# The small edge products of a graph network's first layer, partly in four 32-row tiles

**Profiler page.** One profiled execution on the slowest core, in us unless ns is written; L12 is line 12 of the kernel. 1 busy time (PEld: TensorE's weight loads), 2 busy tenths in 40 slices (PEclk: granted clock), 3 DMA queues, 4 the chain that ended last, 5 costly groups with the idle time before them and its releaser, 6 DMA issues.

```text
span 1537.9 us, 34102 instructions
## 1 busy us (share of the span) xinstructions
PE 1521.3 (99%) x7768; PEld 1294.0 (84%) x7768; DVE 1380.1 (90%) x3583; ACT 1334.3 (87%) x2162; POOL 941.2 (61%) x567
## 2 busy tenths in 40 slices
PE   9999999999999999999999999999999999999996
PEld 8998888888888888888888888888888888888885
DVE  6666899999999999999999999999999999899997
ACT  3337899999999999999999999999999999999997
POOL 5337788778878877887887787878887400000003
PEclk9999999999999999999999999999999999999998
DMA  9964355555555545555554555555555433333332
GB/s 299 339 185 83 57 96 98 93 100 93 99 94 100 96 94 95 101 94 96 94 99 93 100 93 99 94 99 92 100 94 99 89 92 83 90 83 92 82 83 81
DMA packets 339212, 163.16 MB, mean 106 GB/s; under 512 B 273410, under 2 KB 306400, under 8 KB 339180
## 3 DMA queue, kind: packets, MB, share of 16 engines
q1 hardware_dynamic: 172780, 152.28, 36.8%
q0 software_dynamic: 166400, 10.51, 13.4%
HBM read 81.66 MB, written 80.19 MB: 105 GB/s over the span
## 4 chain that ended last, share of the span: by engine, by line
PE 98%; DVE 1%; ACT 0%; issue 0%; POOL 0%; DVEq 0%; ACTq 0%; POOLq 0%
PE bank L675 12%; PE bank L676 12%; PE bank L677 12%; PE l_both L647 6%; PE l_both L639 6%; PE l_both L648 6%; PE bank L660 6%; PE l_both L640 6%; PE bank L659 6%; PE l_both L641 6%; PE bank L661 6%; PE bank L688 6%; PE bank L588 5%; PE bank L722 3%; PE l_both L564 1%; PE bank L564 1%
## 5 line engine op out<-in xcount | busy, mean ns | idle before, releaser
L519 POOL DMA_INDIRECT node_sums<-sums_out,rows_out x400 | 846.5, 2116 | 219.6 <-issue 213.9
L1086 DVE TENSOR_TENSOR h_lo<-h,h_hi 128x500 fp32r<-128x500 f32 x400 | 269.6, 689 | 54.9 <-ACT h_hi L819 53.3
L675 PE MATMUL bank<-h_hi,w_hi 128*128 128x500 f32 x800 | 311.2, 389 | 0.0
L676 PE MATMUL bank<-h_lo,w_hi 128*128 128x500 f32 x800 | 311.2, 389 | 0.0
L677 PE MATMUL bank<-h_hi,w_lo 128*128 128x500 f32 x800 | 310.6, 388 | 0.0
L814 ACT ACTIVATE h<-bank,b_col 128x500 f32<-128x500 f32 x400 | 269.7, 674 | 39.2 <-PE bank L677 34.3
L1159 DVE TENSOR_TENSOR h_lo<-h,h_hi 128x1000 fp32r<-128x1000 f32 x200 | 241.1, 1206 | 26.9 <-ACT h_hi L860 22.3
L819 ACT ACTIVATE h_hi<-h 128x500 fp32r<-128x500 f32 x400 | 249.3, 623 | 17.9 <-ACT h L814 4.2
L851 ACT ACTIVATE h<-l_both 128x1000 f32<-128x1000 f32 x200 | 201.3, 1007 | 56.2 <-PE l_both L648 48.6
L860 ACT ACTIVATE h_hi<-h 128x1000 fp32r<-128x1000 f32 x200 | 207.2, 1036 | 2.6
L1130 DVE TENSOR_SCALAR out_rows<-y_rows,mean,rstd 125x128 f32<-125x128 f32 x573 | 203.3, 413 | 0.0
(11 more groups left out here) (126 smaller groups left out, 2871.5 us busy)
## 6 DMA issues: line engine op xcount, KB each, us to landing
x_in<-xT SPq DMA_DIRECT2D x200, 250.0 KB, 4.8
out<-out_rows SPq DMA_DIRECT2D x192, 250.0 KB
node_sums<-out_rows SPq DMA_DIRECT2D x30, 625.0 KB, 8.5
agg_in<-node_sums SPq DMA_DIRECT2D x200, 93.8 KB
edges<-edge_rows SPq DMA_DIRECT2D x50, 196.0 KB, 6.0
node_sums<-sums_out,rows_out POOLq DMA_INDIRECT x400, 4.7
out<-y_rows SPq DMA_DIRECT2D x8, 240.0 KB
yT<-target_rows SPq DMA_DIRECT2D x2, 195.3 KB
```

Source lines behind the costliest of these rows:

```text
L519: nc.gpsimd.indirect_dma_start(table, bass.IndirectOffsetOnAxis(ap=rows_out[:, b, u:u + 1], axis=0), sums_out[:, b, u, :], None, bounds_ch ...
L675: nc.tensor.matmul(o, w2_hi[:, t, cols], h1_hi[:, d, t, :], start=(t == 0), stop=False)
L676: nc.tensor.matmul(o, w2_hi[:, t, cols], h1_lo[:, d, t, :], start=False, stop=False)
L1086: nc.vector.tensor_tensor(h2_lo[:, d, m, :], h2[:, m, :], h2_hi[:, d, m, :].bitcast(F32), ALU.subtract).then_inc(h2_lo_ready, 1)
```

**Old kernel.**

- time, median of 3: 1539.64 us
- profiled execution: its own time, span: 1539.69 us, 1537.9 us
- TensorE busy: 1521.3 us (99% of the span), granted clock 0.997
- weight loads busy (beside the matmuls): 1294.0 us (84%)
- VectorE busy: 1380.1 us (90%)
- ScalarE busy: 1334.3 us (87%)
- GpSimd busy: 941.2 us (61%)
- share of TensorE in the chain that ended last: 98%

**Computes.**

```python
agg_edge = segment_sum(edge_attr, dst, num_segments=100000)     # 100000 x 48
collected = concatenate([x, agg_edge], axis=1)                  # 100000 x 176
h = silu(collected @ W1 + b1)
h = silu(h @ W2 + b2)
new_u = x + h @ W3 + b3
out = layernorm(x + new_u)
```

**Patch.** For a pair of groups, the product of the rest of the edge weights with the high sums leaves the full matmuls. The first 32 of the 48 rows go into four matmuls of 32 rows, one in each quarter of the array's rows (two groups times two halves), each with a PSUM bank of its own, placed once per pair in the even step. The other 16 rows are held in 16 more rows of the full tile, so that one full matmul per half and group is left. For that the edge tile grows to 128 rows, the sums are loaded a second time in part (64 B per node), and two DMAs per pair copy 32 high rows of each group into another tile, `agg_rest`. Layer 1 now has four banks (two groups); layer 3 and the transposed result share one bank, so that each waits for the reader of the other. The edge sums are turned and split one step earlier, the residual addition and half of the rest of `h2` move in VectorE's order, ScalarE's copy of the result goes between two operations of `h2`, and four matmuls in the first step that only kept the engine awake go. The weights of the edge part come from the host in the new layout and are split on GpSimd.

```diff
-        aggT = sb("aggT", [AGG_ROWS, 2, GROUP], F32R)
+        aggT = sb("aggT", [128, 2, GROUP], F32R)
+        agg_rest = sb("agg_rest", [128, GROUP], F32R)
...
-        l1_ps, l2_ps = bank[0:2], bank[2:4]
-        l3_ps, yT_ps, aggT_ps = bank[4], bank[5], bank[6]
+        l1_ps, l2_ps = (bank[0:2], bank[2:4]), bank[4:6]
+        l3_ps, yT_ps, aggT_ps = bank[6], bank[6], bank[7]
...
+        def edge_rows_of(d):
+            return (d * TURN_ROWS, TURN_ROWS - d * TURN_ROWS)
...
 # SyncE, step(s)
+                if s.has(2) and s.slot(2, 2) == 1:
+                    sp.wait_ge(agg_hi_ready, s.done(2))
+                    if s.has(0):
+                        sp.wait_ge(rest_done, s.pairs(0))
+                    for d in range(2):
+                        at = edge_rows_of(d)[0]
+                        sp.dma_start(agg_rest[at + TILE_ROWS:at + 2 * TILE_ROWS, :].bitcast(F32),
+                                     aggT[at:at + TILE_ROWS, d, :].bitcast(F32)).then_inc(rest_copied, 16)
...
-                    sp.dma_start(agg_in[:, s.slot(4, AGG_RING) // 2, :, at:at + EDGE_DIM],
-                                 table[bass.ds(s.first_node(4), GROUP), :]
-                                 .rearrange("(p j) c -> p j c", j=NODES_J))\
-                        .then_inc(agg_landed[s.slot(4, AGG_RING)], 16)
+                    rows = table[bass.ds(s.first_node(5), GROUP), :].rearrange("(p j) c -> p j c", j=NODES_J)
+                    to = agg_in[0:NODES_P, s.slot(5, AGG_RING) // 2, :, at:at + TURN_ROWS]
+                    sp.dma_start(to[:, :, 0:EDGE_DIM], rows).then_inc(agg_landed[s.slot(5, AGG_RING)], 16)
+                    sp.dma_start(to[:, :, EDGE_DIM:], rows[:, :, TILE_ROWS:]).then_inc(agg_landed[s.slot(5, AGG_RING)], 16)
...
 # TensorE
             def layer_1_edges(s, m):
                 d = s.off % 2
-                nc.tensor.matmul(o, w1e_hi[:, cols], aggT[:, d, :], start=False, stop=False)
-                nc.tensor.matmul(o, w1e_lo[:, cols], aggT[:, d, :], start=False, stop=True).then_inc(l1_done, 1)
+                nc.tensor.matmul(l1_ps[d][m][:, 0:GROUP], w1e[:, d, m * 128:(m + 1) * 128], aggT[:, d, :],
+                                 start=False, stop=True).then_inc(l1_done, 1)
+
+            def layer_1_rest(s):
+                pe.wait_ge(rest_copied, s.landed(0, 2, per=32))
+                for d in range(2):
+                    for m in range(HALVES):
+                        k = 2 * d + m
+                        rows = slice(k * TILE_ROWS, (k + 1) * TILE_ROWS)
+                        moving = aggT[rows, d, :] if m == 0 else agg_rest[rows, :]
+                        last = nc.tensor.matmul(l1_ps[d][m][:, 0:GROUP], w1e_rest[rows, m * 128:(m + 1) * 128], moving,
+                                                start=(d == 1), stop=False)
+                last.then_inc(rest_done, 1)
 
             def layer_3(s, at=None):
...
-                    if at is None and s.has(-3):
+                    if at is None and s.has(-4):
+                        pe.wait_ge(y_rows_ready, s.done(-4))
+                    elif at is None and s.has(-3):
                         pe.wait_ge(yT_ready, s.done(-3))
...
 # turn_y
-                    pe.wait_ge(yT_ready, s.done(-3))
+                    pe.wait_ge(yT_ready, s.done(-2 if s.has(0) else -3))
...
 # step(s): even steps run both halves of layer_1_nodes, then layer_1_rest, then the edges
+                    if even:
+                        if s.has(-1):
+                            pe.wait_ge(h1_ready, s.done(-1))
+                        for m in range(HALVES):
+                            layer_1_nodes(s, m)
+                        layer_1_rest(s)
+                    for m in range(HALVES):
+                        if not even:
+                            layer_1_nodes(s, m)
+                        if m == 0:
+                            pe.wait_ge(aggT_ready, s.done(0))
+                        layer_1_edges(s, m)
...
 # VectorE, step(s)
+                        if j == STATS_FIRST:
+                            split_h2(late, 1)
...
+                add_x(s)
+                if s.has(2) and (s.in_loop or s.group(2) >= HOISTED):
+                    agg_rest_of(s)
...
-                add_x(s)
+                if s.has(-1):
+                    split_h2(s, 0)
                 norm_part(8, None)
-                if s.has(-1):
-                    for m in range(HALVES):
-                        split_h2(s, m)
```

More of the change, by code:

```diff
@@ L47 @@
 TURN_ROWS = 64
-AGG_ROWS = TURN_ROWS + EDGE_DIM
-LOW, HIGH = slice(0, EDGE_DIM), slice(TURN_ROWS, AGG_ROWS)
+TILE_ROWS = 32
+TWICE = EDGE_DIM - TILE_ROWS
+assert EDGE_DIM + TWICE == TURN_ROWS
 RING = 8
@@ L76 @@
 HOISTED = 2
-AWAKE = 4
+STATS_FIRST = 2
 LO_ROWS = 64
@@ L110, in slot, with landed @@
         return (self.off + k) % ring
-    def landed(self, k, ring=RING):
-        return self.ring_no * (16 * RING // ring) + 16 * ((self.off + k) // ring + 1)
+    def landed(self, k, ring=RING, per=16):
+        return self.ring_no * (per * RING // ring) + per * ((self.off + k) // ring + 1)
     def group(self, k):
@@ L121, in first_node, with build_gnn @@
         return self.ring_no * (-RING * GROUP) + (self.groups - 1 - self.off - k) * GROUP
-def build_gnn(nc, xT, edge_rows, target_cols, target_rows, W1, b1, W2, b2, W3, b3, out):
+def build_gnn(nc, xT, edge_rows, target_cols, target_rows, W1, edge_W1, W2, b2, W3, b3, out):
     groups = xT.shape[0]
@@ L205, in build_gnn @@
         x_flat = x_in[:].rearrange("p g n -> p (g n)")
+        w1e_raw = within(agg_in[:].rearrange("p a j c -> p (a j c)"), 0, 128, (3, HID))
         reach = within(y_flat, 2 * CHUNK * EDGE_TILE, chunks, (CHUNK, groups))
@@ L228, in build_gnn @@
         zeros = out_rows[:].rearrange("p g j c -> p (g j c)")
-        l1_both = ctx.enter_context(nc.psum_tensor("l1_both", [128, HALVES, 512], F32))
-        bank = [l1_both[:, 0, :], l1_both[:, 1, :]]
-        bank += [ctx.enter_context(nc.psum_tensor(f"bank{i}", [128, 512], F32)) for i in range(2, 8)]
-        l1_ps, l2_ps = bank[0:2], bank[2:4]
-        l3_ps, yT_ps, aggT_ps = bank[4], bank[5], bank[6]
+        l1_both = [ctx.enter_context(nc.psum_tensor(f"l1_both{d}", [128, HALVES, 512], F32)) for d in range(2)]
+        bank = [l1_both[k // 2][:, k % 2, :] for k in range(4)]
+        bank += [ctx.enter_context(nc.psum_tensor(f"bank{i}", [128, 512], F32)) for i in range(4, 8)]
+        l1_ps, l2_ps = (bank[0:2], bank[2:4]), bank[4:6]
+        l3_ps, yT_ps, aggT_ps = bank[6], bank[6], bank[7]
         t_row_ps, sums_ps = bank[0:4], bank[4:6]
-        l3_last, y_last = bank[0], bank[6]
+        l3_last, y_last = bank[0:2], bank[7]
         y_last_rows = y_last[0:NODES_P, :].rearrange("p (j c) -> p j c", j=NODES_J)
@@ L282, in build_gnn @@
         zero_dmas = ZERO_PARTS + 1
+        WEIGHT_LOADS, SPLITS = 6, 14
         assert zeros_n % (2 * ZERO_PARTS) == 0 and zero_cols >= spare_rows * EDGE_DIM // 128 and ZERO_PER_FOUR * (chunks // 4) <= ZERO_PARTS
-        front = [Step(0, s, groups) for s in range(-4, 2 * RING)]
+        front = [Step(0, s, groups) for s in range(-5, 2 * RING)]
         tail = [Step(0, s, groups) for s in range(groups - RING, groups)]
@@ L366, in step @@
                         .then_inc(x_landed[s.slot(3)], 16)
[L367 to L370, removed]
+                if s.has(5):
+                    if s.has(5 - AGG_RING):
+                        sp.wait_ge(aggT_done, s.pairs(5 - AGG_RING))
+                    if not s.in_loop and s.group(5) == 0:
                         sp.wait_ge(dve_setup, NEEDS_READY)
-                        sp.wait_ge(agg_cleared, 1)
-                    need = sp.value_load(tiles_needed[0:1, bass.ds(s.group(4), 1)], min_val=1, max_val=tiles)
+                        sp.wait_ge(weights_split, SPLITS)
+                    need = sp.value_load(tiles_needed[0:1, bass.ds(s.group(5), 1)], min_val=1, max_val=tiles)
                     sp.wait_ge(tiles_landed, need)
-                    at = s.slot(4, 2) * TURN_ROWS
-                    sp.dma_start(agg_in[:, s.slot(4, AGG_RING) // 2, :, at:at + EDGE_DIM],
-                                 table[bass.ds(s.first_node(4), GROUP), :]
-                                 .rearrange("(p j) c -> p j c", j=NODES_J))\
-                        .then_inc(agg_landed[s.slot(4, AGG_RING)], 16)
+                    at = s.slot(5, 2) * TURN_ROWS
+                    rows = table[bass.ds(s.first_node(5), GROUP), :].rearrange("(p j) c -> p j c", j=NODES_J)
+                    to = agg_in[0:NODES_P, s.slot(5, AGG_RING) // 2, :, at:at + TURN_ROWS]
+                    sp.dma_start(to[:, :, 0:EDGE_DIM], rows).then_inc(agg_landed[s.slot(5, AGG_RING)], 16)
+                    sp.dma_start(to[:, :, EDGE_DIM:], rows[:, :, TILE_ROWS:]).then_inc(agg_landed[s.slot(5, AGG_RING)], 16)
                 if s.has(-LAG):
@@ L481, in _ @@
             pool.wait_ge(weights_split, 2)
```

(138 more changed lines are left out.)

43 lines of the change are left out of this document (21 added, 22 removed).

**Estimate beforehand.** The prediction took never-idle TensorE to bound the node part: 1539.6 us before, minus 45 us of TensorE work saved, plus 5 us of waits, gives 1500 us, range 1478 to 1532.

**Effect.** New time over old: 1.0063, so slower.

The changed kernel took 1549.5 us (median of 4 runs, 1545.9 to 1551.9) against 1539.76 us before (median of 4): a ratio of 1.0063, 95% interval 1.0051 to 1.0076. The profiled execution took 1547.16 us, its span 1545.4 us.

The account below looks back on a forecast made before the run.

Parts of the forecast that it names:

- TensorE sets the end: Node part: TensorE is never idle, 400.00 of 400 us at clock 1.00, with a pair of groups 13.98 us long.
- four full matmuls of 0.23 us leave each pair of groups: TensorE, per pair of groups: taking out four full matmuls removes 4 x 0.23 = 0.91 us.
- The four 32-row matmuls run side by side and cost 0.30 us: TensorE, per pair: the four small matmuls in their row tiles take little more than one, estimated at 0.30 us.
- 0.16 us for entering and leaving: TensorE, per pair: changing the kind of work costs 0.08 us entering the tiles and 0.08 us leaving.
- forecast gain of 45: TensorE: net 0.91 - 0.30 - 0.16 = 0.45 us saved a pair, 45 us over 100 pairs.
- VectorE has 3% to spare: Node part: VectorE, busy 13.1 us a pair, stays just below the new pair of 13.5 us.
- 5 us cover the waits of the shared bank: Layer 3 and the transposes share a bank; 5 us in all were allowed for the resulting waits.
- The wait that had been named: End of a step: transposes wait for that step's addition, moved ahead of about 1.9 us of VectorE's work, which just about suffices.
- The extra DMAs lie off the path: The added DMAs, like the longer weight split, were taken to lie off the path; no time was added for them.
- The front stays within 2 us: Start of the kernel: its time was to change by no more than 2 us.
- The strongest way to slower: Small matmuls run serially, each full length: nothing saved, switches cost 16 us, with 5 us waits 1561 us; chance of slower 0.10.

**Why the prediction was wrong.**

The kernel got slower by 0.6% (9.7 us), where 2.6% faster (40 us) had been forecast. TensorE does save work, 0.29 us per pair of groups, 29 us in all. The main cause of the outcome is that the saving was made by a schedule that waits where the old one did not: about 12 us at the start and 22 us while the scatter runs, together more than the 29.

- **TensorE sets the end, and four full matmuls of 0.23 us leave each pair of groups.** Right: before, the engine was busy 400.00 of 400 us, and a pair took 14.00 us.
- **The four 32-row matmuls run side by side and cost 0.30 us, with 0.16 us for entering and leaving, so 0.45 us a pair are saved.** Side by side was right (all start within 0.01 us), the size was not. The group adds 0.63 us: 0.10 for the step in, 0.43 for the group, 0.10 behind it. The 0.30 us had no row behind it, and most of the miss lies there. The saving is 0.29 us, and the changed kernel's pair of 13.71 us behind the scatter confirms it (14.00 before). This term alone took 16 us from the forecast gain of 45. The Trainium skill (TensorE: Matmul & The Clock Gate, Measured speedup vs the span model) has four row tiles of 512 columns at 3.07 times the speed of one after another; that would be 0.91 / 3.07 = 0.30 us, an estimate. Here the group holds the engine 0.43 us beside two slow steps, 1.4 times the speed in all (0.91 / 0.63). It also states that changing the tiling mode drains the engine (TensorEngine Tiling (Array Packing), Key Properties); the slow steps on either side agree with that.
- **VectorE has 3% to spare, and 5 us cover the waits of the shared bank.** With the copies of the next step this part failed by the most: 22 us of waiting against 5. While the scatter (GpSimd's writing of the edge sums) runs, the changed kernel's pair took 14.00 us on average against 13.71 us without it, 0.29 x 76 = 22 us; some 14 of them are this step's and 8 the copies'. The wait that had been named, the transposes for the addition, was small: between 180 and 1240 us their weight loads waited 5.8 us. The one that had not been named was larger: layer 3's weight loads waited 17.9 us for the rest of `h2`, 0.7 us before. With no copies and VectorE relieved of 0.67 us a group (the rest of x no longer made) the pair was 13.72 us during the scatter; with no copies alone it was 13.90 us. An old-order kernel with two matmuls fewer per pair ran at 13.59 us, the new order with the same matmuls and neither tiles nor copies at 13.76 us. So it was not VectorE's load alone, which the old order carries at 96% busy (385.19 of 400 us), but what the new order makes hang on it: half of the rest of `h2` is made in the next step, behind the first statistics, which wait for ScalarE's copy of the result (21.5 us between 180 and 1240 us, none before), and layer 3 needs it about 3 us into that step. The shared bank, the order and the second load of the sums were not tried apart. A busy share says how much an engine has to do, not how late it may be.
- **The extra DMAs lie off the path.** Wrong. Taking the copies out brought 13.3 us (1549.5 to 1536.2 us). The chain is: high of the odd group on ScalarE, issue on SyncE's queue, landing, use, with about 5 us between issue and use, and no slack: 12 of 76 pairs stood for it. With VectorE relieved and the copies kept 33 of 75 did, 33 us in all, and that kernel was the slowest (1563.5 us); why its copies come late more often stays open.
- **The front stays within 2 us.** Wrong by 10 us: group 2 starts at 143.8 us in place of 131.7. Sums are turned one step earlier and asked for one step earlier, but the scatter delivers them no earlier. Loading x of the first groups ahead of all sums and issuing the first copies sooner mostly moved the stall: TensorE then stood 7.75 us at the turning of the sums of groups 2 and 3, and 3.9 of 12.1 us came back. The copies are not needed for this loss: the new order without tiles and copies started group 2 at 143.5 us. Four matmuls that had kept TensorE awake in the first step went with the change; what they would have saved was not tried alone.
- **The strongest way to slower: the small matmuls run one after another, 1561 us.** Not what happened. The kernel got slower by waits, not by work.

The sum with the measured terms: -29 (TensorE) + 12 (front) + 22 (scatter part) = +5 us, against 7.5 us between the two profiled spans. The 22 us split by the pairs of the runs: 14.00 to 13.90 us when the copies went, 8 us over 76 pairs, and 13.90 to 13.72 us when VectorE was relieved as well, 14 us. The 13.3 us between the kernel times with and without the copies are these 8, about 2.5 in the front (group 2 started at 141.3 us without them) and a rest within the 6 us over which the changed kernel's own runs spread.

**What to carry to other kernels.**

Before taking matmuls from an engine that is never idle, list what its instructions will wait for in the new order and how far ahead each is ready at the shorter period; a copy by DMA with as much latency as lead, or an operation moved behind another engine's result, can give the whole gain back. Price small row tiles with the steps into and out of them: here four in one group cost 2.7 plain matmuls (0.63 / 0.23), where two had been forecast. And price the start separately when it stands behind a producer with its own pace, here the scatter: asking for the sums one step earlier did not bring them earlier, and what was queued behind the request waited too.

**What the runs showed of the hardware.**

VectorE's scaling of 128 columns from SBUF took 437 ns on average while GpSimd issued the indirect DMAs and 341 ns when it was silent (428 and 340 ns in the kernel before), while the statistics of the same rows stayed at 284 and 286 ns. Which of GpSimd or its DMAs does it was not tried.

TensorE's granted clock was 0.82 on average between 122 and 160 us in the changed kernel and 1.00 before: after 11.5 us of standing the same small matmuls took 0.78 us in place of 0.49 and a plain step 0.42 us (139.59 to 140.01 us) in place of 0.23, that is, the lower level of 1.2 GHz. Part of the 12 us of the front is this; how much was not worked out. The window's row, changed kernel (columns as in the earlier trace rows; the last but two is the clock):

```profile
122.00:160.00 38.00, 26.21 (x114) 20.07 (x113) 18.66 (x29) 22.54 (x34) 27.71 (x15) 0.82 0.50 81
```

Four matmuls in different row quarters and PSUM banks start within 0.01 us of each other:

```profile
134.95 0.78 PE L689 MATMUL l_both<-aggT,w1e_rest 32*128 32x500 f32 x1 [11.50 <-DMA agg_rest<-aggT]
134.95 0.78 PE L689 MATMUL l_both<-agg_rest,w1e_rest 32*128 32x500 f32 x1
134.96 0.78 PE L689 MATMUL l_both<-aggT,w1e_rest 32*128 32x500 f32 x1
134.96 0.78 PE L689 MATMUL l_both<-agg_rest,w1e_rest 32*128 32x500 f32 x1
```
